# Layer norms split by tiles and row halves, root weights read before the row store, router and rank products reshaped, last experts in five weight buffers

**Profiler page.** One profiled execution on the slowest core, in us unless ns is written; L12 is line 12 of the kernel. 1 busy time (PEld: TensorE's weight loads), 2 busy tenths in 40 slices (PEclk: granted clock), 3 DMA queues, 4 the chain that ended last, 5 costly groups with the idle time before them and its releaser, 6 DMA issues.

```text
span 3768.4 us, 39442 instructions
## 1 busy us (share of the span) xinstructions
PE 3318.4 (88%) x15269; PEld 2725.6 (72%) x15297; DVE 1650.1 (44%) x2465; ACT 1142.5 (30%) x1611; POOL 1099.1 (29%) x624
## 2 busy tenths in 40 slices
PE   3999993999999999988969982999989999999765
PEld 3998872777788888845435552888879998899664
DVE  7457888888866666452320005111122111221301
ACT  1224444555556565431001112211122211211111
POOL 5740003766676776400010003213211110111000
PEclk9999996999999999988988996999989999999867
DMA  2442233233334443302034324101111110210136
GB/s 96 135 120 83 85 103 139 95 110 97 103 100 144 144 145 109 106 7 76 1 123 155 134 81 160 45 29 51 33 45 52 52 32 20 72 50 32 63 136 225
DMA packets 194150, 337.96 MB, mean 90 GB/s; under 512 B 22004, under 2 KB 129840, under 8 KB 193112
## 3 DMA queue, kind: packets, MB, share of 16 engines
q1 hardware_dynamic: 131544, 282.56, 22.4%
q10 hardware_dynamic: 54272, 36.18, 3.1%
q0 software_dynamic: 8192, 17.32, 1.4%
HBM read 266.08 MB, written 71.57 MB: 90 GB/s over the span
## 4 chain that ended last, share of the span: by engine, by line
PE 68%; DVE 15%; issue 6%; ACT 4%; POOL 4%; DMA 3%; SPq 0%; ACTq 0%; DVEq 0%; POOLq 0%
PE psum L839 31%; PE psum L814 17%; PE psum L1054 4%; DVE junk L1655 3%; PE psum L918 2%; PE psum L919 2%; PE psum L920 2%; PE psum L1006 2%; DVE PMf L1682 2%; POOL RWl L771 1%; PE psum L859 1%; PE psum L992 1%; ACT HBh L1239 1%; DVE PMf L1688 1%; PE psum L1027 1%
## 5 line engine op out<-in xcount | busy, mean ns | idle before, releaser
L771 POOL TENSOR_TENSOR RWl<-RWr,RWh 128x768 fp32r<-128x768 f32 (+1 forms) x80 | 153.8, 1925 | 803.8 <-ACT RWh L1394 803.7
L839 PE MATMUL psum<-RWh,YTl 128*128 128x384 f32 (+1 forms) x1120 | 386.6, 345 | 0.0
L839 PE MATMUL psum<-RWl,YTh 128*128 128x384 f32 (+1 forms) x1120 | 386.6, 345 | 0.0
L839 PE MATMUL psum<-RWh,YTh 128*128 128x384 f32 (+1 forms) x1120 | 386.6, 345 | 0.0
L814 PE MATMUL psum<-AF,HHt 128*128 128x512 f32 x960 | 374.4, 390 | 0.0
L814 PE MATMUL psum<-AF,HLt 128*128 128x512 f32 x960 | 373.9, 389 | 0.0
L692 POOL TENSOR_TENSOR HBl<-HBr,HBh 128x1024 fp32r<-128x1024 f32 x96 | 243.0, 2532 | 274.3 <-ACT HBh L1239 274.3
L839 PE MATMUL psum<-PMh,HBh 128*128 128x512 f32 x768 | 305.6, 398 | 0.3 <-DVE PMl L1694 0.3
L839 PE MATMUL psum<-PMh,HBl 128*128 128x512 f32 x768 | 299.5, 390 | 0.0
L839 PE MATMUL psum<-PMl,HBh 128*128 128x512 f32 x768 | 299.5, 390 | 0.0
L1401 ACT ACTIVATE YTh<-psum 128x512 fp32r<-128x512 f32 x160 | 93.8, 597 | 659.0 <-PE psum L814 562.8
(11 more groups left out here) (291 smaller groups left out, 6544.2 us busy)
## 6 DMA issues: line engine op xcount, KB each, us to landing
HBr<-hs_d SPq DMA_DIRECT2D x96, 512.0 KB, 3.4
W2r<-in_L_gnn_W_dram SPq DMA_DIRECT2D x96, 384.0 KB, 3.1
EW<-in_L_ffn_w_dram SPq DMA_DIRECT2D x24, 1152.0 KB, 9.1
hs_d<-HS ACTq DMA_DIRECT2D x64, 384.0 KB, 2.7
W1r<-in_L_gnn_W_dram SPq DMA_DIRECT2D x16, 1152.0 KB, 7.5
AR<-adj_d SPq DMA_DIRECT2D x18, 1024.0 KB, 5.9
GW<-in_L_ffn_w_dram SPq DMA_DIRECT2D x16, 1152.0 KB, 7.9
RWr<-in_L_gnn_w_rel_dram SPq DMA_DIRECT2D x39, 384.0 KB, 3.1
```

What stands on the lines that cost most here:

```text
L771: pool.tensor_tensor(RWl[:, k, 0:fo], RWr[:, k % 2, 0:fo], RWh[:, k, 0:fo].bitcast(fp32), SUB).then_inc(s_rwl, 1)
L839: mm = pe.matmul(o_, l, r, start=(j == 0), stop=(j == n - 1))
```

**Old kernel.**

| What | Value |
|---|---|
| median of three executions | 3764.59 us (3764.3 to 3768.28) |
| profiled execution, its own time | 3770.14 us |
| profiled execution, span | 3768.4 us |
| TensorE products busy | 3318.4 us (88%) |
| VectorE busy | 1650.1 us (44%) |
| ScalarE busy | 1142.5 us (30%) |
| GpSimd busy | 1099.1 us (29%) |
| moved, mean rate | 337.96 MB, 90 GB/s |
| TensorE share of the chain that ended last | 68% |

**Computes.**

```python
x = x + gat_two_layers(layernorm(x))               # dense attention, 8 heads, then 1 head
f = layernorm(x)                                   # first feed-forward, 8 experts, top 2
logits = f @ Wr                                    # 1024 x 8
x = x + experts_top2(f, capacity) + (silu(f @ s1) * (f @ s3)) @ s2
h = concat([layernorm(x), node_emb[node_type]])    # 1024 x 896
for w_rel, w_root, b in three_layers:              # relational graph layers
    h = relu(sum_r(mean_over_edges_r(h @ w_rel[r])) + h @ w_root + b)
x = x + h
f = layernorm(x)                                   # last feed-forward, 8 experts, top 1
p = softmax(f @ router_w); e = argmax(p)
position = cumsum(one_hot(e), axis=0) * one_hot(e) # 128 rows an expert
h = gelu(rows_of(f, e) @ w1[e] + b1[e])            # 768 -> 384
x = x + max(p) * gelu(h @ w2[e] + b2[e])           # 384 -> 768
```

**Patch.** The statistics of a tile's norm are taken as soon as the tile is complete, between the sums of the stage before, and root and scaling go by halves of four tiles. Logits come from twelve products with the router weights as stationary operand and 512 rows as moving operand, and are turned back by eight small transposes. The ranks come from eight products of falling width. The first two rows of root weights are read ahead of the store of x; type embeddings are written ahead of the combining sums. The last experts get five weight buffers and four row buffers, and the loads of four experts are issued ahead of the routed rows; rows are turned one expert ahead. The output is stored by tiles. In places the loops are written out.

```diff
-        GW = [(cut("GW1", 18432 + 4608 * b, [KD, M0]), cut("GW2", 20736 + 4608 * b, [KM, D])) for b in range(2)]
+        NW = 5
+        GW = [(cut("GW1", at, [KD, M0]), cut("GW2", at + 2304, [KM, D])) for at in (27648, 32256, 36864, 41472, 12288)]
+        LN1 = cut("LN1", 21504, [NT, D])
+        LT1 = cut("LT1", 6144, [KD, N])
+        LG1 = cut("LG1", 20480, [N])
+        GO = cut("GO", 21504, [2, D])
+        GD = [cut("GD", 23040 + D * b, [D]) for b in range(4)]
+        GB = [cut("GB", 46080 + D * b, [D]) for b in range(4)]
+        GT = cut("GT", 49152, [2, KD, C1])
+        GA = cut("GA", 16896, [KM, C1])
+        gb1 = [cut("gb1", 17280 + 8 * b, [KM]) for b in range(4)]
...
-            sp.wait_ge(s_comb, 2 * NT)
-            sp.dma_start(x2_d, XN.rearrange("p t d -> p (t d)")).then_inc(s_x2, 16)
+            def keep_rows():
+                sp.wait_ge(s_comb, 2 * NT)
+                sp.dma_start(x2_d, XN.rearrange("p t d -> p (t d)")).then_inc(s_x2, 16)
...
-                weight_loads(0, root.rearrange("(k p) n -> k p n", p=P), 0, first=lay == 0)
-                sp.wait_ge(s_z_ev, lay * 64 - 48) if lay else sp.wait_ge(s_hn, 1)
+                weight_loads(0, root.rearrange("(k p) n -> k p n", p=P), 0, first=lay == 0, between=keep_rows if lay == 0 else lambda: None)
+                if lay:
+                    sp.wait_ge(s_z_ev, lay * 64 - 48)
...
-            sp.wait_ge(s_x3, 16)
-            sp.dma_start(Wr, io['L1_ffn_router_w'].rearrange("(k p) e -> p k e", p=P)).then_inc(s_wr, 16)
...
+            def expert1_weights(e):
+                if e >= 2:
+                    sp.wait_ge(s_fw[e % 2], 64 * (e // 2))
+                for w, v in zip(GW[e % NW], fw_v):
+                    sp.dma_start(w, v[e]).then_inc(s_fw[e % 2], 16)
+                sp.dma_start(gb1[e % 4], fb_v[e], allow_slow_non_contiguous=True).then_inc(s_fw[e % 2], 16)
+                sp.dma_start(GB[e % 4], io['L1_ffn_b2'][e].partition_broadcast(P)).then_inc(s_fw[e % 2], 16)
+            def expert1_rows(e):
+                if e >= 2:
+                    sp.wait_ge(s_dr[e % 2], 48 * NX // 2 + 16 * (e // 2))
+                if e >= 4:
+                    sp.wait_ge(s_ft_mm, (e - 3) * 2)
+                sp.dma_start(GD[e % 4], disp1_d[e * C1:(e + 1) * C1, :]).then_inc(s_dr[e % 2], 16)
+            sp.wait_ge(s_x3, NT)
+            sp.dma_start(Wr, io['L1_ffn_router_w'].rearrange("(k p) e -> p k e", p=P)).then_inc(s_wr, 16)
+            for e in range(4):
+                expert1_weights(e)
+            sp.wait_ge(s_disp1, 16 * NT)
+            for e in range(4):
+                expert1_rows(e)
+            for e in range(4, NX):
+                sp.wait_ge(s_f2, (e - 4) * 2 + 2)
+                if e >= NW:
+                    sp.wait_ge(s_f2, (e - NW) * 2 + 2)
+                expert1_weights(e)
+                expert1_rows(e)
+            out_v = out.rearrange("(t p) d -> t p d", p=P)
+            for t in range(NT):
+                sp.wait_ge(s_comb, 2 * NT + t + 1)
+                sp.dma_start(out_v[t], XN[:, t, :]).then_inc(s_out, 16)
+            sp.wait_ge(s_out, 16 * NT)
...
-            def turn_rows(n):
-                pe.wait_ge(s_ln, NT * (2 * n + 2))
+            def turn_rows(n, from_):
                 for g in range(2 * KD):
-                    k, hf = g // 2, g % 2
+                    hf, k = g // KD, g % KD
+                    if k == 0:
+                        pe.wait_ge(s_ln, NT * (2 * n + 1) + 4 * hf + 4)
                     if g >= 4:
                         pe.wait_ge(s_xt_ev, 12 * (n + 1) + g - 3)
+                    elif n == 0:
+                        pe.wait_ge(s_x1, 13 + g)
+                    else:
+                        pe.wait_ge(s_z_ev, 3 * 64 - 3 + g)
                     for t in range(4):
-                        mm = pe.transpose(psum[:, 4 + g % 4, t * P:(t + 1) * P], LN[:, 4 * hf + t, k * P:(k + 1) * P], ident[:, :])
+                        mm = pe.transpose(psum[:, 4 + g % 4, t * P:(t + 1) * P], from_[:, 4 * hf + t, k * P:(k + 1) * P], ident[:, :])
                     mm.then_inc(s_xt_mm, 1)
-            def logits(n):
-                pe.wait_ge(s_xt_ev, 12 * (n + 2))
+            def logits(n, lt, lg, between=lambda: None):
                 pe.wait_ge(s_wr, 16 * (n + 1))
+                for hf in range(2):
+                    pe.wait_ge(s_xt_ev, 12 * (n + 1) + KD * (hf + 1))
+                    for k in range(KD):
+                        mm = pe.matmul(psum[0:NX, hf, :], Wr[:, k, :], lt[:, k, hf * NH:(hf + 1) * NH], start=(k == 0), stop=(k == KD - 1))
+                    mm.then_inc(s_lg, 1)
+                between()
+                pe.wait_ge(s_le, 2 * n + 2)
                 for t in range(NT):
-                    for k in range(KD):
-                        mm = pe.matmul(psum[:, 0, t * NX:(t + 1) * NX], LT[:, k, t * P:(t + 1) * P], Wr[:, k, :], start=(k == 0), stop=(k == KD - 1))
+                    mm = pe.transpose(psum[:, 2, t * NX:(t + 1) * NX], lg[0:NX, t * P:(t + 1) * P], ident[0:NX, 0:NX])
                 mm.then_inc(s_lg, 1)
-            turn_rows(0)
-            logits(0)
+            turn_rows(0, LN)
             pe.wait_ge(s_sw, 48)
...
                 mm.then_inc(s_sg_mm, 1)
-            for j in range(6):
+            logits(0, LT, LG, lambda: shared_up(0))
+            for j in range(1, 6):
                 shared_up(j)
...
-            turn_rows(1)
-            logits(1)
+            turn_rows(1, LN1)
+            logits(1, LT1, LG1)
             pe.wait_ge(s_rt_in, 2)
-            for t in range(NT):
-                for j in range(t + 1):
-                    mm = pe.matmul(psum[:, 0, t * NX:(t + 1) * NX], ones[:, :] if j < t else before[:, :], rt[:, 2, j, :], start=(j == 0), stop=(j == t))
+            pe.matmul(psum[:, 0, 0:NT * NX], before[:, :], rt[:, 2, :, :].rearrange("p t e -> p (t e)"), start=True, stop=False)
+            for j in range(NT - 1):
+                mm = pe.matmul(psum[:, 0, (j + 1) * NX:NT * NX].rearrange("p (t e) -> p t e", e=NX), ones[:, :], rt[:, 2, j, :].unsqueeze(1).to_broadcast([P, NT - 1 - j, NX]),
+                               start=False, stop=(j == NT - 2))
             mm.then_inc(s_rr_mm, 1)
             s_fw = (s_fw0, s_fw1)
             pe.wait_ge(s_idx, 2)
-            def expert1(e, i, b, reuse):
-                w1, w2 = GW[b]
-                pe.wait_ge(s_fw[b], i * 80 + 80)
+            def rows_turned(e):
+                pe.wait_ge(s_dr[e % 2], 48 * NX // 2 + 16 * (e // 2 + 1))
                 for j in range(2):
-                    if reuse:
+                    if e:
                         pe.wait_ge(s_ft_ev, e * 2 + (j - 1))
                     for k in range(3):
-                        mm = pe.transpose(psum[:, j, k * P:(k + 1) * P], GD[b][:, (3 * j + k) * P:(3 * j + k + 1) * P], ident[:, :])
+                        mm = pe.transpose(psum[:, j, k * P:(k + 1) * P], GD[e % 4][:, (3 * j + k) * P:(3 * j + k + 1) * P], ident[:, :])
                     mm.then_inc(s_ft_mm, 1)
+            rows_turned(0)
+            for e in range(NX):
+                w1, w2 = GW[e % NW]
                 pe.wait_ge(s_ft_ev, e * 2 + 2)
+                pe.wait_ge(s_fw[e % 2], 64 * (e // 2 + 1))
                 for m in range(KM):
-                    if reuse:
+                    if e:
                         pe.wait_ge(s_f1, e * 3 + (m - 2))
-                    group(bank(2 + m, C1), [(w1[:, k, m * P:(m + 1) * P], GT[:, k, :]) for k in range(KD)], s_f1_mm)
+                    group(bank(2 + m, C1), [(w1[:, k, m * P:(m + 1) * P], GT[:, e % 2, k, :]) for k in range(KD)], s_f1_mm)
+                if e + 1 < NX:
+                    rows_turned(e + 1)
                 pe.wait_ge(s_f1, e * 3 + 3)
                 for hf in range(2):
-                    if reuse:
+                    if e:
                         pe.wait_ge(s_f3, e * 2 + (hf - 1))
                     group(bank(6 + hf, HD), [(GA[:, m, :], w2[:, m, hf * HD:(hf + 1) * HD]) for m in range(KM)], s_f2_mm)
-            expert1(0, 0, 0, False)
-            expert1(1, 0, 1, True)
-            with pe.Fori(1, NX // 2) as i:
-                expert1(i * 2, i, 0, True)
-                expert1(i * 2 + 1, i, 1, True)
...
-            def turned_rows(n):
-                root_of_variance(n + 1)
+            def root_of_variance(n, hf):
+                act.wait_ge(s_var, 2 * n + hf)
+                act.activation(rstd[:, 4 * hf:4 * hf + 4], rstd[:, 4 * hf:4 * hf + 4], ACT.Sqrt).then_inc(s_std, 1)
+            def turned_rows(n, lt, lg):
+                for hf in range(2):
+                    root_of_variance(2 * n + 1, hf)
                 for g in range(2 * KD):
-                    k, hf = g // 2, g % 2
+                    hf, k = g // KD, g % KD
                     act.wait_ge(s_xt_mm, 12 * (n + 1) + g + 1)
-                    act.activation(LT[:, k, hf * NH:(hf + 1) * NH], bank(4 + g % 4), ACT.Copy).then_inc(s_xt_ev, 1)
```

(178 more changed lines are left out.)

41 lines of the change are left out of this document (10 added, 31 removed).

**Effect.** Run time went down by 2.3%.

The changed kernel takes 3678.22 us (median of 4 runs, 3677.1 to 3685.98) against 3765.4 us before (median of 4, 3764.3 to 3768.28), a ratio of 0.9765 with a 95% interval of 0.9745 to 0.9786. The profiled executions are 93.0 us apart (3768.4 and 3675.4 us), 5.8 us more than the medians: that of before (3770.14 us) lies above all four measured executions, that of after (3677.1 us) is the shortest of its four. In which stage the extra lies is not known.

A forecast was written before the change was run, and what follows sets the result against it. TensorE, 88% busy, sets the end but often stands still where the change acts, so nearly all removed there counts. Terms 25 + 15 + 28 + 9 + 6 = 83 us give 3682 us, range 3662 to 3705.

The forecast's parts named there:

- Last experts: Last expert stage: wait for rows goes and turns hide, 13.3 us an expert becoming about 12; 9 us gained.
- 8.91 us row wait: Last experts before the change: 8.91 us of waiting for gathered rows, forecast to go.
- Weights in front of the rows: Last experts' queue: four experts' weights, about 11 MB at 232 GB/s, land near 3606 us, routing near 3595; 10 us given back.
- Last norm and router: Before the last experts: VectorE 7 us sooner, logits 17.70 to about 6 us, ranks 15.54 to about 2; some 38 us.
- First router: First feed-forward norm: some 12 us of norm off the chain, 19.03 us of logits become 10.6 us, half hidden; 25 us.
- Middle norm: After the first experts' combines: one 6.4 us step and about 11 us leave, 7 to 9 us delay added; 15 us.
- one step of root weights: Middle norm: two root rows come before the store, so one step of 6.4 us goes.
- 7 to 9 us of delay back: Middle norm: embedding and statistics on VectorE delay the combines by an estimated 7 to 9 us.
- Output by tiles: End of the kernel: storing the output by tiles shortens the closing 9.7 us by 6 us.
- The other side, slower: Early reads crowd the queue, weights come at half rate, VectorE's added work stalls last products: 3780 us; slower 0.01.

**Why the prediction was right in its total, and wrong in several of its steps.**

The forecast was 3682 us and faster; 3678.22 us were measured, 87.2 us less than before where 83 us were forecast. The total is good by luck: one part was forecast 22 us too small, three were 3 to 6 us too large, one met its number with wrong terms, and they offset each other.

**The main cause.** The matrix engine had stood still in the stages around the norms, the routing and the last experts, and that time was removed: of the 93.0 us between the two traces 59.0 us are such idle time, and 34.0 us are shorter product time. The two largest parts are the last experts (31.1 us) and the last norm with its router (28.7 us), then the first router (19.6 us) and the middle norm (9.4 us). What gave the parts ahead of the last experts is read from the two traces and the program's order; no run puts one of these parts back. In the last experts the cause is the turning of each expert's rows one expert ahead, on top of deep loads: with turning put back and every buffer kept, the kernel took 3706.39 us (ratio 0.9825 against 0.9765, 22.6 us more) and the stage 99.5 us against 73.4 us. The deep loads (four experts ahead, in five weight and four row buffers) and written-out loops alone brought 5.1 us of the stage (104.6 to 99.5). But turning ahead depends on them, on the rows above all: with weights and rows of only two experts ahead and turning ahead kept, the kernel took 3750.06 us; with weights two ahead but rows four ahead and in front of the weights, 3700.73 us.

**Last experts, forecast 9 us, measured 31.1 us: mis-sized.** The forecast took away the wait for rows and let an expert fall from 13.3 to about 12 us; it fell to 8.61 us. Its 9 us are hardly more than the 8.91 us row wait that it named, so the hidden turning was priced at next to nothing; in the traces the engine's idle time in this stage fell by 17.9 us. It also priced the products at their time of before, and that time contained the lower clock: the same 432 product records took 85.64 us before and 72.36 us after. Six of the seven later groups of 36 first-weight product records took 5.8 to 5.9 us before, where they take 4.18 us after, without a pause. With turning put back and two spare products filling the pause of 1.9 us, all seven took 4.29 us and the stage fell from 99.5 to 93.1 us at more work. The mean granted clock of the stage was 0.87 of 2.4 GHz before, and 0.95 after. The Trainium skill, "TensorE: Matmul & The Clock Gate", in the section "What's actually happening", has the clock at one of two levels only, 1.2 and 2.4 GHz; a mean such as 0.87 is then a mixture, and a group of 5.91 us, 1.4 times 4.18 us, is one that ran partly at the low level. The traces agree: with turning put back, such a group has a mean clock of 0.71 with 0.50 in its middle, and the quick groups 1.00; and in the middle stage, products of one form follow each other at 0.37 us and, once the clock has risen, at 0.21 us.

**Weights in front of the rows give back 10 us: wrong.** Four experts' weights, 11 MB ahead of the routed rows on one queue, were to hold the rows back some 10 us beyond the routing. The rows landed 3.10 us after the scatter that writes them, against 3.01 us before the change: with only two experts' weights ahead the first turn came at 3576.34 us, with four at 3575.78 us. The step used the mean rate of a stage (232 GB/s) as if it were the most that the queue can do; the burst ran at 361 GB/s over its length and 384 GB/s in its middle, and the trace of before had shown 398 to 414 GB/s in bursts.

**Last norm and router, forecast 38 us before that give-back and 28 us with it, measured 28.7 us: a hit by luck.** The terms that the forecast named, 7 us of norm, 11.7 us of logits (17.70 to about 6 us) and 13.5 us of ranks, add up to 32 us; the other 6 us of its 38 us have no term. The surplus and the give-back that did not come nearly cancel. The vector engine's end came 7.1 us sooner, and the ranks took 3.6 us in place of 15.5 us, a gain of 11.9 us. The step that failed is the logits: half of the twelve wide products (router weights stationary, 512 rows moving) were to be hidden. In the matrix engine's program all row turns come ahead of the first wide product, and the second half's turns wait for the norm, so all twelve (10.41 us) lay open; with 1.3 us to turn the logits back, the logits gained 5.9 us. The row turns that lay open fell from 9.1 to 5.4 us, so that turns and logits together gained 9.7 us. A kernel with the first half's wide products put between the turns was not run.

**First router, forecast 25 us, measured 19.6 us: same cause, and a wait not seen.** The forecast had some 12 us from the norm and 19.03 us of logits down to 5.3 us. The wide products started 14.8 us after the last attention product in place of 23.4 us, a gain of 8.6 us; and all twelve lay open, for 12.36 us at a mean clock of 0.85, a gain of 6.7 us. The other 4.3 us came behind them, and the forecast had no term for it: 3.1 us of it are three groups of products in the stretch behind the routing, the same work before and after, which took 11.0 us at a mean clock of 0.54 before and 7.9 us at 0.78 after. The wide products also stood behind the wait for the shared expert's weights, whose 12.46 us load had been hidden under the longer norm before. With that wait put behind them they started 5.2 us sooner, took 10.4 us, and the shared expert's products came 7.2 us sooner.

**Middle norm, forecast 15 us, measured 9.4 us: direction of each term right, sizes not.** The forecast's own terms, one step of root weights (6.4 us) and about 11 us of norm and embedding off, 7 to 9 us of delay back, add up to 8 to 10 us and not to 15 us; that this sum meets the 9.4 us is luck. From the end of the combining sums to the first root product the time fell from 50.4 to 27.1 us, a gain of 23.3 us where the terms had 17.4 us: norm, embedding and row turns together were worth some 17 us. Embedding, statistics and scaling among the sums delayed their end by 11.4 us and not 7 to 9 us. And the first root products now met a low clock, for which the forecast had no term: the matrix engine had stood still for 6.41 us before them, and the first 22 of them took 7.07 us at a granted clock of 0.60. Before the change they took 4.57 us at 1.00, behind 4.89 us of row turns that had ended 1.23 us earlier. With the type embeddings written behind the sums, the sums ended 39.4 us after the last expert product in place of 44.9 us, so they are a part of the delay and not all of it.

**Output by tiles, forecast 6 us, measured 3.3 us.** The time behind the last sum fell from 9.7 to 3.1 us, 6.7 us, as forecast; but from the last expert product to that sum it grew from 19.8 to 23.1 us, which the forecast had no term for. The gathers set the pace there, and the last of them on the chain took 7.21 us from issue to landing beside the tile stores, against 4.85 us for the last one before. That the stores slow it was not tested.

**The other side, slower.** The early reads were feared to crowd the queue until the kernel is slower than before. That did not come. With loads of only two experts ahead each expert takes about 20.3 us, but not by crowding: the stage moved 151 GB/s there, against 221 GB/s in the changed kernel, and each expert's rows were asked for too late. With weights two ahead and rows four ahead and in front, the kernel took 3700.73 us: so of the 68 us that two loads ahead cost against the changed kernel, some 47 us are the place and depth of the rows in the queue.

**What to carry to other kernels.**

Price the work behind a removed pause at the rate of an engine without pauses, and not at that of the old profile; and take a queue's rate from a stretch in which it was never short of requests. When the next item's preparation is moved between two halves of the present item on an in-order engine, first see that its input has been asked for more than two items earlier: two were too few here, four were enough. Before counting a product as hidden, read the engine's program order: it is hidden only if nothing that waits longer stands in front of it. And add the named terms of a forecast up again: two parts of this one were not the sum of theirs.

**What was not expected of the hardware.**

- Pauses of 1.8 to 1.9 us, once per expert of 11 to 13 us, were enough to bring part of the next products to the low clock in four of seven experts; two spare products of 0.94 us each in the pause prevented it in all seven. The slow groups show a mean clock of 0.71, with transfers of 359 GB/s beside them and with 35 GB/s alike.
- The wide stage of the first experts, the same 990 product records in each trace, with waits of the matrix engine of at most 1.05 us between them, took 309.1, 311.7, 306.5 and 317.2 us in four kernels, at mean granted clocks of 0.95, 0.95, 0.96 and 0.93. A group of 72 product records took 19.66 us at full clock and up to 22.70 us, and five, six, four and all eight of the experts were above 20 us. Nothing in these kernels changes this stage itself; a comparison of some 5 us behind it has to allow for that.
